# One product for the last value and gate units, later down products, and channel halves added on GpSimd

**Profile.** How to read it: one execution, slowest core, us unless ns; L and a number is a source line. 1 busy time by engine, 2 the same in 40 slices (tenths; PEclk the granted TensorE clock), 3 DMA queues, 4 the chain that set the end, 5 groups by cost and what they waited for, 6 DMA issues and landing times. The chain is left out here.

```text
span 4220.8 us, 70160 instructions
## 1 busy us (share of the span) xinstructions
PE 3889.4 (92%) x27516; PEld 2084.3 (49%) x27516; DVE 2706.7 (64%) x4529; ACT 2085.8 (49%) x5411; POOL 1286.4 (30%) x1056
## 2 busy tenths in 40 slices
PE   7978879797999999999999999999999999997988
PEld 3543344343555555555555555555555555553543
DVE  2444457635777777777777877777777876774432
ACT  2322222124566566655666666665566666662232
POOL 0002000003523553345533552355533652330000
PEclk9989999898999999999999999999999999998899
DMA  2000000002100210011100210011100210010000
GB/s 64 1 23 1 13 20 1 20 1 83 36 14 19 59 34 19 19 42 41 36 19 14 59 39 14 19 49 45 27 16 19 59 34 19 14 39 13 1 24 20
DMA packets 70827, 114.54 MB, mean 27 GB/s; under 512 B 21676, under 2 KB 41321, under 8 KB 70249
## 3 DMA queue, kind: packets, MB, share of 16 engines
q1 hardware_dynamic: 70504, 110.11, 9.5%
HBM read 61.85 MB, written 4.19 MB: 16 GB/s over the span
## 5 line engine op out<-in xcount | busy, mean ns | idle before, releaser
L1933 POOL TENSOR_TENSOR l2f_by_token<-l2f_by_token,l2f_sin_part 128x512 f32<-128x512 f32 x384 | 509.4, 1329 | 1649.7 <-DVE l2f_sin_part L1755 1649.7
L41 PE MATMUL l2f_ps<-l2f_wqkv,l2f_xs 128*128 128x512 f32 x1152 | 680.3, 591 | 36.9 <-DVE l2f_sin_part L1755 31.4
L2011 ACT ACTIVATE l2f_by_token<-l2f_ps,l2f_neg_max 128x128 f32<-128x128 f32 x1536 | 548.8, 417 | 61.3 <-DVE l2f_neg_max L1763 61.3
L1939 POOL TENSOR_TENSOR l2f_by_token<-l2f_by_token,l2f_rnorm 128x512 f32<-128x512 f32 x384 | 399.2, 1071 | 176.8 <-ACT l2f_rnorm L1989 176.8
L42 PE MATMUL l2f_ps<-l2f_wqkv_low,l2f_xs 128*128 128x512 bf16 x1152 | 452.2, 393 | 0.0
L43 PE MATMUL l2f_ps<-l2f_wqkv,l2f_xs_low 128*128 128x512 bf16 x1152 | 449.8, 390 | 0.0
L1751 DVE TENSOR_TENSOR l2f_by_token<-l2f_ps,l2f_rotary 128x512 f32<-128x512 f32 x384 | 263.2, 685 | 207.7 <-ACT l2f_qk_squares L1978 203.6
L1978 ACT ACTIVATE l2f_qk_squares<-l2f_ps 128x512 f32<-128x512 f32 x384 | 224.3, 591 | 338.4 <-PE l2f_ps L43 338.4
L2011 ACT ACTIVATION_READ_ACCUMULATOR l2f_by_token<-l2f_ps,l2f_neg_max 128x1 f32 x1536 | 380.5, 256 | 0.0
L1613 PE MATMUL l2f_ps<-l2f_qT,l2f_wo 128*128 128x512 f32 x768 | 378.4, 615 | 0.0
L41 PE MATMUL l2f_ps<-l2f_xn_high,l2f_w 128*128 128x512 f32 (+1 forms) x576 | 321.1, 557 | 32.6 <-DVE l2f_lows L1837 29.5
(11 more groups left out here) (454 smaller groups left out, 7481.8 us busy)
## 6 DMA issues: line engine op xcount, KB each, us to landing
l2f_v_by_window<-l2f_v_by_window SPq DMA_DIRECT2D x168, 256.0 KB, 3.1
l2f_by_token<-in_L_ffn_Wqkv SPq DMA_DIRECT2D x72, 256.0 KB, 2.9
l2f_by_token<-in_L_ffn_W SPq DMA_DIRECT2D x36, 256.0 KB, 3.0
l2f_wo<-in_L_ffn_Wo SPq DMA_DIRECT2D x6, 1024.0 KB, 5.7
l2f_rotary<-in_rotary SPq DMA_DIRECT2D x6, 512.0 KB, 3.7
x<-in_xT SPq DMA_DIRECT2D x2, 1024.0 KB, 6.5
l0f_w<-in_L_ffn_W SPq DMA_DIRECT2D x2, 1024.0 KB, 5.6
l1f_weights<-in_L_ffn_w SPq DMA_DIRECT2D x2, 1024.0 KB, 6.4
```

The source lines that it names most:

```text
L41: pe.matmul(out, weights[0].bitcast(F32R), moving[0].bitcast(F32R), start=start, stop=False)
L1933: pool.tensor_tensor(part, part, tsn[:, n % 2, :], ALU.add).then_inc(rope_ready.sem, 1)
L1939: pool.tensor_tensor(view, view, r, ALU.mult).then_inc(tok_ready.sem, 1)
L2011: ins = act.activation(prob[:, p % 2, (a2 * NT + t) * P:(a2 * NT + t + 1) * P], ps[:, h % 4, t * P:(t + 1) * P], ACT.Exp, bias=negmax[:, h ...
```

**Starting point.**

| | before |
|---|---|
| time, median of 3 runs | 4222.41 us (4207.19 to 4238.32) |
| profiled execution, its own time | 4222.58 us |
| its span | 4220.8 us |
| TensorE (PE) busy | 3889.4 us, 92% |
| VectorE (DVE) busy | 2706.7 us, 64% |
| ScalarE (ACT) busy | 2085.8 us, 49% |
| GpSimd (POOL) busy | 1286.4 us, 30% |

**Task.**

```python
for i in range(6):
    x = attn_layer(shift_tokens(x), Wqkv[i], q_scale[i], k_scale[i], Wo[i]) + x
    x = ffn_layer(shift_tokens(x), ln_g[i], ln_b[i], W1[i], b1[i], W2[i], b2[i]) + x

def ffn_layer(x, g, bln, W1, b1, W2, b2):
    mu = x.mean(-1, keepdims=True)
    var = ((x - mu) ** 2).mean(-1, keepdims=True)
    xn = (x - mu) / jnp.sqrt(var + 1e-05) * g + bln
    hg = xn @ W1 + b1                       # 256 -> 2 * 682
    a, gate = jnp.split(hg, 2, -1)
    return a * jax.nn.gelu(gate, approximate=False) @ W2 + b2
```

**Modification.** The six hidden units become four of 128, one of 106 and one of 64. The last unit's value and gate columns lie side by side in `w1`, so that one product gives both, value on partitions 0 to 63 and gate on 64 to 127 of one bank. The last two down products go behind the first scores: that of unit 4 into the place of unit 5, that of unit 5 into the attention, behind the second pair's scores; the update of `x` (`finish`) moves with it on VectorE. The mean's and the variance's two products become one each, of a sum that GpSimd makes; the variance stands one unit later in the order. Loads and splits of the weights follow the new layout (14 blocks a layer in place of 10, five loads of biases in place of one). The load of ScalarE's exponential table behind the last gelu now stands ahead of the first exponentials.

```diff
-    FR = F - (NF - 1) * P
+    FR = P // 2
+    ROWS = [P] * (NF - 2) + [F - FR - (NF - 2) * P, FR]
+    FIRST = [sum(ROWS[:f]) for f in range(NF)]
...
+        x_sum = ln.sq[:, 1, :]
...
-            between = {(0, 2): ["mean"], (0, 4): ["var"], (0, 5): [("xn", 0)], (1, 0): [("xn_high", 0), ("xn", 1)], (1, 1): [("xn_high", 1), ("xn_low", 0)],
+            between = {(0, 2): ["mean"], (0, 5): ["var", ("xn", 0)], (1, 0): [("xn_high", 0), ("xn", 1)], (1, 1): [("xn_high", 1), ("xn_low", 0)],
...
-                       (3, 5): [("down", 3), ("up", 5), ("down", 4)]}
+                       (3, 5): [("down", 3), ("up", 5)]}
...
-            return order + last[0:2] + ["scores"] + ([("down", 5)] if ffn else []) + last[2:4]
+            return order + last[0:2] + ["scores"] + ([("down", 4)] if ffn else []) + last[2:4]
...
 # attention on TensorE
                 for i in range(NP):
                     if i + 1 < NP:
                         scores(it, i + 1)
+                    if i == 0 and before is not None:
+                        down(before, NF - 1)
                     if i >= 1:
                         turn_prob(i - 1)
...
 # up on TensorE
-                for half in (1, 0):
+                if f < NF - 1:
+                    parts = [(ROWS[f], 0, F + FR + FIRST[f]), (ROWS[f], 1, FIRST[f])]
+                else:
+                    parts = [(2 * FR, 0, F - FR)]
+                for rows, bank, first in parts:
                     for k in range(KD):
...
                     elif name == "mean":
-                        pe.wait_ge(x_mid.sem, x_mid.at(it, 1))
-                        ln.pe_mean(pe, lambda k: x_shifted(k, it))
+                        pe.wait_ge(x_summed.sem, x_summed.at(it, 1))
+                        pe.matmul(ps[:, 0, :], K.mean[:, :], x_sum[:, :], start=True, stop=True).then_inc(ln.mean_ready.sem, 1)
                     elif name == "var":
-                        ln.pe_var(pe, it)
+                        pe.wait_ge(squares_summed.sem, squares_summed.at(it, 1))
+                        pe.matmul(ps[:, 1, :], K.mean[:, :], ln.sq[:, 0, :], start=True, stop=True).then_inc(ln.var_ready.sem, 1)
...
 # attention on VectorE
                     if h + 2 < H:
                         maximum(it, h + 2)
+                    if h == 1 and it:
+                        finish(it - 1)
...
 # GpSimd
+            def sum_x(it):
+                pool.wait_ge(x_mid.sem, x_mid.at(it, 1))
+                pool.tensor_tensor(x_sum[:, :], x_shifted(0, it), x_shifted(1, it), ALU.add).then_inc(x_summed.sem, 1)
+
+            def sum_squares(it):
+                pool.wait_ge(ln.squares_ready.sem, ln.squares_ready.at(it, 1))
+                pool.tensor_tensor(ln.sq[:, 0, :], ln.sq[:, 0, :], ln.sq[:, 1, :], ALU.add).then_inc(squares_summed.sem, 1)
+
+            def rest(it, nxt):
+                if it is not None:
+                    sum_x(it)
                 for t in range(NT):
                     for u in range(4):
                         n = 4 * t + u
+                        if n == 3 and it is not None:
+                            sum_squares(it)
                         pool.wait_ge(qk_taken.sem, qk_taken.at(nxt, n + 1))
                         part = qk_tok[:, t % 2, u * BANK:(u + 1) * BANK]
                         pool.tensor_tensor(part, part, tsn[:, n % 2, :], ALU.add).then_inc(rope_ready.sem, 1)
...
 # ScalarE, behind the gelu of up
-                        gelu_last = f < NF - 1
-                        if not gelu_last:
-                            act.preload_act_table_set("natural_log_exp_and_others")
+                        gelu_last = True
```

More of the change, by code:

```diff
@@ L1364, in local_transformer @@
         cleared = s.sig("cleared")
-        wo_loaded, ffn_loaded = s.sig("wo_loaded", 16), s.sig("ffn_vectors_loaded", 16 * 3)
+        wo_loaded, ffn_loaded = s.sig("wo_loaded", 16), s.sig("ffn_vectors_loaded", 16 * 7)
         tab_loaded, tab_ready = s.sig("tables_loaded", 16 * 3), s.sig("tables_ready")
@@ L1371, in local_transformer @@
                       for n in UNITS for k in range(KD)]
[L1372 to L1375, removed]
+        w1_parts = [(0, 0, BANK), (BANK, BANK, F - BANK), (F, 2 * F - FR, FR), (F + FR, F, BANK), (F + FR + BANK, F + BANK, F - FR - BANK)]
+        w1_source = {to: source for to, source, _ in w1_parts}
+        ffn_blocks = [("L2_ffn_W1", w1, w1_low, P, slice(k, k + 1), slice(to, to + width))
+                      for k in range(KD) for to, _, width in w1_parts]
+        ffn_blocks += [("L2_ffn_W2", w2, w2_low, P, slice(f, f + 2), slice(0, D)) for f in range(0, NF - 2, 2)]
+        ffn_blocks += [("L2_ffn_W2", w2, w2_low, ROWS[f], slice(f, f + 1), slice(0, D)) for f in (NF - 2, NF - 1)]
         qkv_split = s.sig("wqkv_split", 2 * len(qkv_blocks))
@@ L1396, in local_transformer @@
         z_ready, x_done = s.sig("z_ready"), s.sig("x_done", ahead=1)
+        x_summed, squares_summed = s.sig("x_halves_summed"), s.sig("squares_summed")
+        x_sum = ln.sq[:, 1, :]
         block = s.block()
@@ L1447, in load_block @@
                     sp.wait_ge(split.sem, split.at(l, 2 * (n - SLOTS) + 2))
-                source = a[name][bass.ds(l, 1), chunks.start * P:(chunks.stop - 1) * P + rows, columns]
+                first = FIRST[NF - 1] if chunks.start == NF - 1 else chunks.start * P
+                if name == "L2_ffn_W1":
+                    columns = slice(w1_source[columns.start], w1_source[columns.start] + columns.stop - columns.start)
+                source = a[name][bass.ds(l, 1), first:first + (chunks.stop - 1 - chunks.start) * P + rows, columns]
                 width = (chunks.stop - chunks.start) * (columns.stop - columns.start)
@@ L1483, in _ @@
                     .then_inc(ffn_loaded.sem, 16)
-                sp.dma_start(b1[:, :, :], a["b1_columns"][one, :, :].rearrange("l p (g k) -> p (l g) k", g=2))\
-                    .then_inc(ffn_loaded.sem, 16)
+                b1_in = a["b1_columns"][one, :, :].rearrange("l p (g k) -> p (l g) k", g=2)
+                sp.dma_start(b1[:, :, 0:NF - 1], b1_in[:, :, 0:NF - 1]).then_inc(ffn_loaded.sem, 16)
+                spill = P - ROWS[NF - 2]
+                for half in range(2):
+                    to = half * FR
+                    sp.dma_start(b1[to:to + spill, half, NF - 1:NF], b1_in[P - spill:P, half, NF - 2:NF - 1], allow_slow_non_contiguous=True)\
+                        .then_inc(ffn_loaded.sem, 16)
+                    sp.dma_start(b1[to + spill:to + FR, half, NF - 1:NF], b1_in[0:FR - spill, half, NF - 1:NF], allow_slow_non_contiguous=True)\
+                        .then_inc(ffn_loaded.sem, 16)
                 sp.dma_start(b2[:, :], a["b2_columns"][one, :, :].rearrange("l p k -> p (l k)"))\
@@ L1575, in scores, with attention @@
                 ins.then_inc(s_ready.sem, 1)
-            def attention(it):
+            def attention(it, before):
                 def turn_prob(p):
@@ L1639, in up @@
             def up(it, f):
-                rows = P if f < NF - 1 else FR
                 if f == 0:
@@ L1646, in up @@
                     pe.wait_ge(hidden.sem, hidden.at(it, f))
-                for half in (1, 0):
+                if f < NF - 1:
[3 more added lines that the diff above has]
+                for rows, bank, first in parts:
                     for k in range(KD):
-                        columns = slice(half * F + f * P, half * F + f * P + rows)
-                        ins = split_matmul(pe, ps[0:rows, 1 - half, :], (w1[:, k, columns], w1_low[:, k, columns]),
+                        columns = slice(first, first + rows)
+                        ins = split_matmul(pe, ps[0:rows, bank, :], (w1[:, k, columns], w1_low[:, k, columns]),
                                            (xn[:, k, :], xn_low[:, k, :]), start=k == 0, stop=k == KD - 1)
@@ L1654, in down @@
             def down(it, f):
-                rows = P if f < NF - 1 else FR
+                rows = ROWS[f]
                 pe.wait_ge(g_ready.sem, g_ready.at(it, f + 1))
@@ L1697, in _ @@
             for it in range(PASSES - 1):
-                attention(it)
+                attention(it, it - 1 if it else None)
                 rest(it, it + 1)
-            attention(PASSES - 1)
+            attention(PASSES - 1, PASSES - 2)
             rest(PASSES - 1, None)
@@ L1777, in take_out, with finish @@
                 dve.tensor_copy(qT[:, p, :], ps[:, 6, :]).then_inc(o_taken.sem, 1)
+            def finish(it):
+                dve.wait_ge(z_ready.sem, z_ready.at(it, 1))
+                for m in range(KD):
+                    xm = x_of(m, it, 1)
+                    ins = dve.scalar_tensor_tensor(out=xm, in0=ps[:, 4 + m, :], scalar=b2[:, m:m + 1], in1=xm,
+                                                   op0=ALU.add, op1=ALU.add)
+                ins.then_inc(x_done.sem, 1)
             def attention(it, nxt, qkv_of=None):
@@ L1843, in rest @@
                         f = at[0]
-                        rows = P if f < NF - 1 else FR
```

(22 more changed lines are left out.)

**Outcome.** New time over old: 1.0051, so slower.

The changed kernel takes 4237.43 us (median; 4228.1 to 4255.85) against 4218.19 us for the kernel before, run beside it: a ratio of 1.0051, 95% interval 1.0041 to 1.0061. The two medians lie 19 us apart: the kernel is slower, with less work on TensorE. The profiled execution took 4237.18 us, its span is 4235.4 us.

A forecast was written before the change was run, and what follows sets the result against it. TensorE, busy for 92% of the span, was taken as the bound: less work but new waits, net +1.0 to +1.7 us in each of 24 passes, 24 to 41 us in all; likeliest 4255 us, range 4195 to 4305.

The forecast's parts named there:

- the sum of 24 to 41 us: Whole stage: net loss of +1.0 to +1.7 us in each of 24 passes, 24 to 41 us in all.
- GpSimd sums the squares behind its third rotary add: Variance: add starts at 2409.36, lasts 1.29 us, sum as long again; variance product starts only near 2411.95, ends near 2412.65.
- TensorE is 2.1 us later at the next token tile's first unit: Behind the variance: saved 1.4 us gone, TensorE some 2.1 us later, normalised input later too; 1.5 to 2.2 us remain.
- The gelu starts about 1.0 us earlier: Pass's end: gelu can't start before its table load ends at 2346.73, about 1.0 us earlier than before the change.
- 0.5 us of the 2.4 us saved at the pass's end survives: Last value and gate products: 3.8 us become 1.4 us, saving 2.4 us, of which 0.5 us survives.
- the late update of x: Pass's end: x's update (1.41 us on VectorE), awaited by the first turn of probabilities, falls behind two normalisations.
- If the squares are summed in time, 91 us fall away: Strongest opposing case: 1.4 + 2.4 us saved every pass, 91 us, for 4131 us; over 1% faster had chance 0.15.
- TensorE's saving of 1.4 us: Mean and variance: each loses one of two float32 products, about 0.7 us each, 1.4 us together.
- The further blocks and loads may add a few us: Weight loading: four more weight blocks and four more small loads per layer may add a few us.
- the forecast's +1.0 to +1.7: Each of 24 passes: predicted net loss in us, after the savings and the new waits.

**Why the prediction was right in its range and wrong in two terms.**

The forecast was 4255 us with 4195 to 4305, slower; measured were 4237 us and a ratio of 1.0051. The direction and the range came out, the sum of 24 to 41 us was a little high (the medians differ by 19 us), and the mechanism was another: in that the number owes something to luck. **The main cause of the slowdown is TensorE's granted clock.** The variance product waits 3.4 us in every pass for a sum on GpSimd; within that wait or just behind it the clock fell to half in 20 of 22 passes, and in two of these once more around the first scores. With products of no use laid into this wait and into the shorter one at the pass's end, and the change otherwise as it is, the clock stayed full in all 22 passes and the kernel took 0.9974 of the time before, in place of 1.0051: the falls cost about 0.77% of the time, 32 us, and without them the change is faster.

Point by point:

- *GpSimd sums the squares behind its third rotary add, so the variance product starts 13.4 us into the unit products and TensorE waits.* Right (2411.95, in a pass whose units start at 2398.57): it starts at 13.07 us in every pass, after a wait of 3.35 to 3.39 us, though the squares had been ready 3 us before the sum began.
- *So TensorE is 2.1 us later at the next token tile's first unit, and 1.5 to 2.2 us of that remain (the first up product comes later by as much).* This is the step that failed. At full clock that unit is 1.7 us later, but the first up product only 0.48 us (23.19 against 22.71 us): the stretch between them has slack on TensorE, which before the change waited 1.05 us there for a bank that VectorE had to read and 1.09 us for the normalised input, and now waits less for both. In the mean the first up product is 1.99 us later; the other 1.5 us are products at half clock. With the sum moved ahead of the rotary add, the variance wait fell to 0.36 us, 2.9 us of waiting for a bank appeared behind it, and a pass at full clock was as long (116.4 against 116.3 us). The prediction took the wait for a delay that stays, and did not ask what an idle TensorE does to its clock.
- *The gelu starts about 1.0 us earlier, held by its table load.* Right: it starts 2.89 us behind the start of the last value and gate product, in place of 3.90.
- *0.5 us of the 2.4 us saved at the pass's end survives.* Too small: 1.1 us. The first scores come 1.77 us earlier, and 0.8 us is given back up to the fourth scores, with a wait of 0.78 us for the late update of x, as foreseen. With mean and variance put back alone, a pass is 1.1 us shorter than before and the kernel takes 0.9932 of the time. The late down products themselves cost 0.8 us a pass: with them put back, and products of no use laid into the variance wait, a plain pass took 115.5 us in place of 116.3 and the kernel 0.9939 of the time before.
- *If the squares are summed in time, 91 us fall away.* Tried, and wrong: the kernel with the sum moved ahead took 1.0016 of the time before. TensorE's saving of 1.4 us lies in a stretch where it waits for other engines, and the root of the variance still stood behind the norms on ScalarE. A kernel with the root ahead of the norms as well was not tried.
- *The further blocks and loads may add a few us.* No clear sign of it: the mean pass exceeds the plain one by 0.46 us before, and by 0.31 and 0.70 us in the two kernels without a fall.

From the traces, then: +0.48 us up to the first up product, -1.08 us behind it, -0.15 us in the passes at a new layer and +1.82 us of half clock (118.44 less 116.62) make +1.07 us a pass. That it lies within the forecast's +1.0 to +1.7 is luck: a term left out, the clock, took the place of one that was too large. (The 1.8 us are 40 us over 22 passes; the rest of the two profiled executions differs by 8 us the other way, so the times show 32 us.)

What stays open: why one idle stretch is followed by a fall and the same one in another pass is not. Behind the same wait of 3.4 us the clock fell in 20 passes and held in 2; around the first scores it fell in 8 of 22 passes with products laid into the variance wait alone and in 1 of 22 with mean and variance put back, with like waits there. The two parts of the GpSimd sums, mean and variance, were not tried apart, and the one product for the last value and gate units was not tried without either of the other two parts.

**What to carry to other kernels.**

Work taken off a busy TensorE gains nothing in a stretch that another engine's chain bounds; the time saved becomes idle time, and idle time had a price of its own here, the half clock that came with it. Look at the granted clock by stretch as soon as a new wait of a few us appears, and test by filling the wait with products that nothing reads: here four a pass were worth 0.8% of the kernel. When a helper engine takes over a step, put it in that engine's order by when its input is ready and by who waits for it, and follow the next engine's order too, or the wait only moves.

**What the runs showed of the hardware.**

- The clock fell from 1.00 to 0.50 at a TensorE wait of 3.4 us, in 20 of 22 passes, and stayed low while TensorE was busy again (0.50 in all of 1340 to 1342 us, full from 1344 on); the float32r matmul on 512 columns then lasted 0.99 us in place of 0.59, and a unit's groups of three matmuls started 1.30 us apart in place of 0.69. The Trainium skill, "TensorE: Matmul & The Clock Gate", section "What's actually happening", says that a monitor of how busy the engine has been sets its clock to half or full; the records here show these two levels alone in this stage.
- A fall does not need one long wait: with products laid into the variance wait alone, the longest single wait around the first scores was 1.1 us, with several short ones near it, and the clock fell there in 8 of 22 passes. With one product of about 1 us in the longest of them too, no fall was left.
- A group of one float32r and two bfloat16 matmuls on 512 columns took 0.69 us with 128 weight columns and 0.92 us with 42 (2344.95 to 2345.87 us in the trace before), from start to start. The narrow unit's four groups took 3.8 us; four of the wide ones take 2.8 us, so the narrow unit cost more than a full one.
